# Cross-attention pairs: the sums are divided between the two halves of a pair

## What was changed

In a pair with units, each half now ends with the sums of one step: two units, even scores, sums of step 2k-2, two units, odd scores, sums of step 2k-1, small job. In the pairs without units both scores come first, and both sums behind them. The other engines' programs are as they were.

```diff
                 for k in range(-LEAD, KEND + 3):
                     units = units_of(k)
-                    for n in units[0:2]:
-                        maximum_unit(n)
-                    if 0 <= k < KEND:
-                        score_start(2 * k)
-                        for j in (0, 2, 1, 3):
-                            mm = score(2 * k, j)
-                        mm.then_inc(s_scores, 1)
-                    if 1 <= k <= KEND:
+                    for half in range(2):
+                        s = 2 * k + half
+                        for n in units[2 * half:2 * half + 2]:
+                            maximum_unit(n)
+                        if 0 <= k < KEND:
+                            score_start(s)
+                            for j in (0, 2, 1, 3):
+                                mm = score(s, j)
+                            mm.then_inc(s_scores, 1)
+                        if 1 <= k <= KEND and units:
+                            sums(s - 2)
+                    if 1 <= k <= KEND and not units:
                         sums(2 * k - 2)
                         sums(2 * k - 1)
-                    for n in units[2:4]:
-                        maximum_unit(n)
-                    if 0 <= k < KEND:
-                        score_start(2 * k + 1)
-                        for j in (0, 2, 1, 3):
-                            mm = score(2 * k + 1, j)
-                        mm.then_inc(s_scores, 1)
                     for kind, i in aux_of(k):
                         small_job(kind, i)
```

## The computation

```python
# _L0_xattn_ref; x is (2, 256, 256), ctx (2, 4096, 128), 16 heads of 16
qh = (q @ Wq + bq).reshape(B, LQ, HEADS, D_K).transpose(0, 2, 1, 3)
kh = (k @ Wk + bk).reshape(B, LKV, HEADS, D_K).transpose(0, 2, 1, 3)
vh = (v @ Wv + bv).reshape(B, LKV, HEADS, D_K).transpose(0, 2, 1, 3)
scores = jnp.einsum('bhqd,bhkd->bhqk', qh, kh) * scale
attn = jax.nn.softmax(scores, axis=-1)
out = jnp.einsum('bhqk,bhkd->bhqd', attn, vh)
...
x = x + _L0_xattn_ref(_layernorm(x, axis=-1), ctx_512, ctx_512, ...)
```

## Where the time went without the edit

| | |
|---|---|
| time, median of 3 runs | 857.61 us (855.4 to 858.0) |
| time of the profiled execution | 855.11 us |
| its span | 853.4 us |
| busy over the span: TensorE, VectorE, ScalarE | 724.5, 544.6, 481.2 us |
| 200 to 300 us (pairs with units): TensorE, VectorE, ScalarE busy | 95.90, 77.12, 72.78 us of 100 |
| 490 to 495 us (pairs without units): TensorE, VectorE, ScalarE busy | 4.54, 0.00, 4.50 us of 5 |
| granted TensorE clock in both stretches | 1.00 |
| one pair with a key job (311.90 to 315.44 us) | 3.54 us |

### One profiled run, no edit

One profiled execution on the slowest core, in us unless ns is written; L12 is line 12 of the kernel. 1 busy time (PEld: TensorE's weight loads), 2 busy tenths in 40 slices (PEclk: granted clock), 3 DMA queues, 4 the chain that ended last, 5 costly groups with the idle time before them and its releaser, 6 DMA issues. The chain is left out here.

```text
span 853.4 us, 15466 instructions
## 1 busy us (share of the span) xinstructions
PE 724.5 (85%) x6192; PEld 455.1 (53%) x6192; DVE 544.6 (64%) x1063; ACT 481.2 (56%) x662; POOL 94.3 (11%) x161
## 2 busy tenths in 40 slices
PE   5798999999999999999998988289997658758984
PEld 3365455565555655556555455255664535447773
DVE  5469687877777777777874018776664668551224
ACT  2222477777776777767677866366555346524221
POOL 0100222003220032200004201200000110110000
PEclk9858699999999999999999999689999769968998
DMA  8759113554235542355420000140000060000000
GB/s 275 102 84 145 26 21 56 75 76 63 38 50 76 75 56 38 57 76 75 58 75 1 2 1 1 35 176 1 2 2 1 1 193 6 14 1 1 1 1 25
DMA packets 23072, 43.93 MB, mean 51 GB/s; under 512 B 8345, under 2 KB 16666, under 8 KB 19926
## 3 DMA queue, kind: packets, MB, share of 16 engines
q1 hardware_dynamic: 22312, 42.56, 28.1%
q10 hardware_dynamic: 690, 0.40, 0.2%
HBM read 17.00 MB, written 0.52 MB: 21 GB/s over the span
## 5 line engine op out<-in xcount | busy, mean ns | idle before, releaser
L659 DVE TENSOR_REDUCE mx<-ps 128x1 f32<-128x512 f32 x448 | 283.7, 684 | 81.3 <-PE ps L718 81.3
L618 ACT ACTIVATE PT<-ps 128x1024 f32<-128x1024 f32 x256 | 260.6, 1024 | 103.6 <-PE ps L736 98.4
L718 PE MATMUL ps<-stack,QSx 48*128 48x512 f32 x512 | 169.1, 514 | 22.2 <-DVE mx L659 16.0
L752 PE MATMUL ps<-PT,Vg 128*32 128x256 f32 x2048 | 140.5, 386 | 5.4 <-ACT PT L618 4.7
L718 PEld LDWEIGHTS ps<-stack,QSx 48*128 48x128 f32 x512 | 69.0, 194 | 125.7 <-DVE mx L659 60.0
L736 PE MATMUL ps<-QTx,stack 50*128 50x256 f32 x1024 | 132.1, 293 | 0.1
L736 PEld LDWEIGHTS ps<-QTx,stack 50*128 50x128 f32 x1024 | 108.3, 188 | 16.4 <-issue 7.7
L752 PEld LDWEIGHTS ps<-PT,Vg 128*32 128x32 f32 x2048 | 52.2, 109 | 49.7 <-ACT PT L618 14.2
L1256 PE MATMUL ps<-identb,big 128*128 128x128 bf16 x464 | 37.5, 233 | 22.9 <-PEq L975 12.5
L1485 DVE TENSOR_REDUCE Qg<-ps 128x2 f32<-128x512 f32 x64 | 41.3, 684 | 15.8 <-PE ps L1288 15.2
L1419 ACT ACTIVATE Vg<-ps 128x1024 bf16<-128x1024 bf16 (+2 forms) x40 | 35.5, 892 | 23.4 <-PE ps L1256 20.8
(11 more groups left out here) (279 smaller groups left out, 906.5 us busy)
## 6 DMA issues: line engine op xcount, KB each, us to landing
stack<-kpt SPq DMA_DIRECT2D x192, 128.0 KB, 4.7
ctxn<-in_ctx_dram SPq DMA_DIRECT2D x8, 512.0 KB, 9.9
ctxT<-in_L_ffn_w_dram SPq DMA_DIRECT2D x8, 512.0 KB, 6.8
big<-in_L_ffn_w_dram SPq DMA_DIRECT2D x8, 512.0 KB, 7.2
kpt<-in_L_attn_Wqkv_w_dram SPq DMA_DIRECT2D x1, 768.0 KB, 5.2
X<-in_x_dram SPq DMA_DIRECT2D x1, 512.0 KB, 4.9
out_dram<-X SPq DMA_DIRECT2D x2, 256.0 KB, 2.2
biases<-in_L_attn_Wqkv_b_dram SPq DMA_DIRECT2D x1, 384.0 KB, 5.4
```

The source lines that it names most:

```text
L618: act.activation(PTs[s % 4], ST[s % 2], ACT.Exp, scale=SCALE).then_inc(s_probs, 1)
L659: dve.tensor_reduce(mx[:, g % 2, u % 8, u // 8:u // 8 + 1], max_bank(n), AX.X, ALU.max).then_inc(s_max_reduced, 1)
L718: pe.matmul(max_bank(n), QSx[t, g % 2, r // 2, :], stack[t, g % 2, r // 4, 512 * c:512 * c + 512], start=True, stop=True).then_inc(s_max_s ...
L752: mm = pe.matmul(ACC[32 * j:32 * j + 32, 0:L], Vg[:, g % 2, v0:v0 + 32], PTs[s % 4][:, L * j:L * j + L], start=(t == 0), stop=(t == SPG - 1))
```

## Forecast, written ahead of the run

TensorE was taken to bound the 112 pairs with units, VectorE close behind where no job follows, and ScalarE the 19 last pairs. The terms -8 - 3 + 4 - 3.5 made about -10.5 us, giving 847 us, range 839 to 856.

## On the chip

The kernel now needs 3.2% less time.

The changed kernel takes 828.9 us (median of 4, 828.28 to 829.72) against 856.5 us for the kernel before (now the median of 4 runs), measured with it on one chip: a ratio of 0.968, 95% interval 0.9655 to 0.9704. The profiled execution took 829.72 us, with a span of 828.0 us against 853.4.

What follows compares the result with a forecast made beforehand.

Steps and rivals of the forecast that it cites:

- the pair without job: In pairs with units and no job, about 44: 2.75 us expected for each instead of 2.94, 8 us less.
- the units wait for banks: In pairs with units, the third and fourth unit wait for a bank: the 13.5 us TensorE spent on reductions.
- its own spacing of 1.3 us for half a pair: With sums behind each half, the twos of units stand some 1.3 us apart, about the pace of two reductions.
- the 13.5 us of TensorE's waits: Profile time TensorE spent waiting on reductions, taken as the third and fourth unit's wait for a bank.
- Pairs with a transpose: Some 20 pairs with a short transpose: about 0.15 us less each, 3 us less.
- The price of the split: Two runs of sums for one: up to 0.14 us a pair; 0.08 us in 47 key or value pairs, 4 us more.
- The last pairs: 19 last pairs, paced by ScalarE: scores first removes most of 0.29 us idle, 0.18 us each, 3.5 us less.
- The slow side of the forecast: All 112 pairs pay 0.14 us or more (16 us), waits only move, last pairs give 3 us: 868 us; slower 0.13.

## Looking back

### Why the prediction was right in its direction and too small in its size

The main cause of the measured 28 us: in the old order TensorE started a pair's third and fourth maximum unit only 0.57 us ahead of the next pair's first two, where no job stood between, too close for the three PSUM banks that the units share. A bank is free again about 1.2 us after its matmul starts (0.53 us until the reduction begins, 0.68 us for it), so the next pair's second unit waited, started 0.70 us behind the first instead of together with it, and held up everything behind it. With one step's sums between them, two units follow the two before them after about 1.24 us, and the wait is all but gone. With reductions of a quarter of the columns and the old order otherwise kept, the kernel dropped from 855.3 to 817.7 us, while the changed order gained far less from the same cut: 321.1 to 315.2 us in the pairs with units at full clock (pairs 5 to 108), against 343.6 to 310.9. There, with reductions 0.40 us shorter, the pair without job in the old order took 0.40 us less (2.94 to 2.54). The Trainium skill, page Perfetto Trace Analysis, section "Optimization Strategy", reads a gap that repeats on the engine that should be saturated as a possible lack of space for the next tile. By that, the traces agree: the gap of up to 0.3 us repeats 46 times between 120 and 480 us in the kernel before, and the list of the changed kernel has none.

- That the units wait for banks, and that the sums between them end this, was right. Of the four units that follow one another, the prediction let two wait, the third and the fourth; in the trace it is the fourth alone.
- The failed step is the size of that term. The prediction put the pair without job at 2.75 us after the change, 8 us less in all. It went from 2.94 to 2.52 us, about 19 us over 45 pairs. The prediction took VectorE's pace for four reductions (2.57 us) and added 0.2 us to it, for which no row gave a reason, and which its own spacing of 1.3 us for half a pair did not ask for. In fact TensorE with even halves needs 2.47 us without any wait, and the pair took 2.52 us, the pace at which VectorE ran its reductions without a pause.
- It also leaned on the 13.5 us of TensorE's waits in the profile as the size of the loss. That view counts only the part in which no matmul is drawn as running: of the 0.7 us that the second unit started late it shows 0.3. The right measure is the distance from a unit's start to the start of the sums behind it: 1.37 us after a pair without job, 1.26 after one with a transpose, about 0.8 after a long job, and 0.67 us in the changed kernel in nearly every pair (0.93 us behind the six with a transpose of the output).
- Pairs with a transpose were put at 3 us less; they gave 18 x 0.43 = 7.7 us. The transposes take one of the three banks too, so their pairs had taken 3.54 us, as much as pairs with a key job.
- The price of the split was put at up to 0.14 us a pair, hidden where no job follows, and 4 us where a long one does. Measured without waits it is 0.14 us with a job and 0.23 us without: 0.14 us for two single runs of sums (2 x 0.57 against 1.00), and 0.09 us more where scores used to lead straight into units of nearly the same shape (0.24 against 0.33 us). Pairs with long jobs got only 0.03 to 0.06 us longer, as they had themselves waited 0.12 to 0.15 us for a bank. The Trainium skill, page TensorEngine Tiling (Array Packing), section "Key Properties", says that changing the tiling mode drains TensorE; the rows agree with it, since the step from the scores (50 rows) to the sums (128 rows, 32 columns) takes 0.33 us and the one from the scores to the units (48 rows) 0.24 us, but no run here separates a drain from other costs of such a step.
- The last pairs were put at 3.5 us less; they gave 4.2 us in the trace and 4.0 us as the only change made. Both scores ahead of the sums keep ScalarE fed, and it now idles 0.20 us in two pairs instead of 0.29 us in each.
- The slow side of the forecast was added up wrongly: 16 us more and 3 us less, from the 857.6 us that the forecast starts from, make about 871 us and not 868.

Had the terms been sized from these rows, the forecast would have been -19 - 7.7 + 2 - 4 = about -29 us, near the measured 28 (over the pairs 5 to 107 alone the two traces have -16.7, -7.7 and +1.8 us); the range, which ended at 839 us, was too narrow on the fast side for a wait whose size had been taken from one view.

### What to carry to other kernels

When several kinds of matmul share few PSUM banks in turn, put long work that needs no such bank between the uses, evenly: here 0.7 us more distance (1.24 us and more instead of 0.57) was worth 0.42 us a pair. To size a wait, measure from start to start of the same instruction over many periods, and charge it to the period that causes it; a list of waits shows only what no running instruction covers. Split a run of matmuls of one shape only where the wait that it removes is longer than the 0.14 to 0.23 us that the split costs here: where a long job separated the units already, leaving the run whole saved 2.6 us.

### What the runs showed that was not expected

The time at which TensorE's granted clock went from 0.5 to 1.0 at the beginning of these pairs lay between 100.0 and 106.8 us in the six traces of this study; they do not show why. In the trace of the changed kernel a pair with a key job that fell in the half clock took 6.24 us, where 3.57 us was the rule. Small effects therefore had to be compared from pair 5 on, where all traces ran at 1.00.

A reduction that reads 128 instead of 512 columns took 0.28 us against 0.68 us: a quarter of the columns for two fifths of the time.
